# Two-sequence decoder: the second sequence's cross features in a buffer of their own, and a new order on every engine

## The diff under test

The features of the second sequence's context move from the shared buffer (banks 2 and 3 of the first sequence's probabilities) into the second sequence's room for expert products, which lies in the buffer that the first sequence's stage A used. TensorE waits for the end of that stage A before it makes them, and the first exponentials of stage B wait for one "C kv" and not for both. The first sequence keeps the shared buffer. The orders of TensorE, ScalarE, VectorE and GpSimd and the PSUM banks are all new: "A1 sc0" stands ahead of "A0 pv0", "C1 fk" behind "M0 pT", and "C1 kv" ahead of "F0 xT". Idle products are 17 in place of 19, in other places. The sums of the second layer's heads are still made by ScalarE within its exponentials. Every operation keeps its shape.

```diff
 ORDER_PE = """
-A0 k@0 | A0 q@1 | A0 sc0@2345 | A0 v@6 | A1 k@7 | A0 tt0.0@0 | A1 q@1 | A1 v@2 | A0 tt0.1@3 | A0 tt0.2@4 | A0 tt0.3@1
-A1 sc0@6750 | A0 pv0@3 | A0 rT@4 | C0 k@1 | A0 pj@2 | A1 tt0.0@4 | A1 tt0.1@3 | C0 v@6 | A1 tt0.2@7 | A0 xT@2
...
-A1 tt1.3@4 | M0 e.8@1 | A1 pv1@5 | M0 e.9@0 | A1 oT@6 | M0 e.10@2 | M0 e.11@4 | M0 e.12@3 | M0 e.13@7 | M0 e.14@5
-M0 e.15@1 | M1 xT@0 | C1 fk@6243 | M0 qkT@7 | M1 e.0@5 | M0 s@1 | M1 lg@0 | M1 e.1@6 | M0 pT@2 | M1 e.2@7 | M0 ao@1
...
-M1 e.6@5 | M1 e.7@4 | M1 e.8@0 | B0 xT@6 | M1 e.9@7 | B0 q@1 | B0 v@2 | B0 k@5 | C1 kv@4 | B0 sc@6351 | M1 e.10@4
...
-B0 pj4@6 | B1 sc@3524 | F0 xT@7 | B1 tt.0@0 | F0 r@61 | B1 tt.1@3 | F0 b.0@7 | F0 b.1@6 | B1 tt.2@5 | F0 b.2@2
...
+A0 k@0 | A0 q@1 | A0 sc0@2345 | A0 v@6 | A1 k@7 | A1 q@0 | A0 tt0.0@1 | A1 v@2 | A0 tt0.1@3 | A1 sc0@6470 | A0 tt0.2@5
+A0 tt0.3@1 | C0 k@3 | A0 pv0@5 | A0 rT@1 | A1 tt0.0@6 | A1 tt0.1@4 | A0 pj@1 | C0 v@5 | A1 tt0.2@6 | C1 k@7 | A0 xT@1
...
+M0 e.14@6 | M0 e.15@2 | M1 e.0@4 | M0 qkT@1 | M1 e.1@5 | M0 s@0 | M1 e.2@3 | M1 e.3@6 | M0 pT@2 | C1 fk@1475 | M0 ao@0
...
+M1 e.7@3 | B0 xT@1 | M1 e.8@0 | B0 q@4 | B0 v@6 | M1 e.9@2 | B0 k@7 | M1 e.10@1 | B0 sc@5302 | M1 e.11@6 | M1 e.12@7
...
+M1 o.5@3 | M1 o.6@4 | M1 o.7@0 | B0 fq@6215 | B0 nd@73 | B1 xT@4 | B1 q@0 | B1 v@6 | B1 k@2 | B0 pj4@1 | B1 sc@5470
+C1 kv@3 | F0 xT@2 | B1 tt.0@1 | F0 r@65 | F0 b.0@2 | F0 b.1@6 | B1 tt.1@4 | B1 tt.2@7 | F0 b.2@1 | B1 tt.3@0 | F0 rT@4
...
 IDLE_PE = """
-C1 k 1 | C0 fk 1 | A1 xT 1 | M0 e.9 1 | B0 nd 6 | F0 xT 6 | B1 tt.0 2 | F0 l.3 1
+A0 sc0 2 | C0 k 1 | A0 tt1.2 1 | C0 kv 1 | M1 ao 2 | B0 fq 1 | B0 nd 3 | B1 q 2
+B1 tt.0 1 | F0 b.3 1 | F0 d.0 1 | F0 b.4 1
 """
...
-                   fk=B.of_turn[0]["probs"][:, 2 * t:2 * t + 2, :].rearrange("p b (j n) -> p (b j) n", j=2))
+                   fk=(M.of_turn[1]["room"][:, 0:2 * BANK].rearrange("p (b n) -> p b n", b=2) if t else
+                       B.of_turn[0]["probs"][:, 0:2, :]).rearrange("p b (j n) -> p (b j) n", j=2))
...
                     if C.turn == 0:
                         pe.wait_ge(w_xr, 48)
+                    else:
+                        pe.wait_ge(A.x_sb[1], 1)
                     pe.wait_ge(C.k_sb, nth(C.k_sb, 1))
...
                     if S is B and B.turn == 0 and j == 0:
-                        act.wait_ge(C.kv_ps, SEQS)
+                        act.wait_ge(C.kv_ps, 1)
```

More of the change, by code:

```diff
@@ L84 @@
 ORDER_PE = """
-A0 k@0 | A0 q@1 | A0 sc0@2345 | A0 v@6 | A1 k@7 | A0 tt0.0@0 | A1 q@1 | A1 v@2 | A0 tt0.1@3 | A0 tt0.2@4 | A0 tt0.3@1
-A1 sc0@6750 | A0 pv0@3 | A0 rT@4 | C0 k@1 | A0 pj@2 | A1 tt0.0@4 | A1 tt0.1@3 | C0 v@6 | A1 tt0.2@7 | A0 xT@2
-A1 tt0.3@5 | A0 sc1@0432 | A1 rT@7 | A1 pv0@1 | C1 k@5 | A0 tt1.0@7 | C1 v@0 | A0 tt1.1@6 | A1 pj@1 | A0 tt1.2@4
-A0 tt1.3@3 | C0 fk@7021 | A0 pv1@6 | A1 xT@4 | A0 oT@3 | A1 sc1@7064 | C0 kv@2 | M0 xT@5 | A1 tt1.0@3 | M0 e.0@1
-M0 e.1@7 | M0 e.2@5 | M0 lg@2 | M0 e.3@0 | M0 e.4@6 | A1 tt1.1@3 | M0 e.5@2 | A1 tt1.2@1 | M0 e.6@3 | M0 e.7@7
@@ L90 @@
-A1 tt1.3@4 | M0 e.8@1 | A1 pv1@5 | M0 e.9@0 | A1 oT@6 | M0 e.10@2 | M0 e.11@4 | M0 e.12@3 | M0 e.13@7 | M0 e.14@5
-M0 e.15@1 | M1 xT@0 | C1 fk@6243 | M0 qkT@7 | M1 e.0@5 | M0 s@1 | M1 lg@0 | M1 e.1@6 | M0 pT@2 | M1 e.2@7 | M0 ao@1
-M1 e.3@0 | M0 o.0@2 | M0 o.1@1 | M0 o.2@4 | M0 o.3@2 | M1 e.4@1 | M0 o.4@5 | M0 o.5@4 | M0 o.6@6 | M0 o.7@7 | M1 e.5@2
-M1 e.6@5 | M1 e.7@4 | M1 e.8@0 | B0 xT@6 | M1 e.9@7 | B0 q@1 | B0 v@2 | B0 k@5 | C1 kv@4 | B0 sc@6351 | M1 e.10@4
-M1 e.11@0 | M1 e.12@7 | M1 e.13@4 | M1 e.14@6 | B0 tt.0@0 | M1 e.15@3 | B0 tt.1@2 | B0 tt.2@7 | M1 qkT@5 | B0 tt.3@4
@@ L95 @@
-B0 rT@1 | M1 s@0 | B0 pv@6 | M1 pT@3 | M1 ao@2 | B0 pj@7 | M1 o.0@5 | M1 o.1@4 | M1 o.2@1 | M1 o.3@0 | M1 o.4@3
-B0 xT4@6 | M1 o.5@2 | M1 o.6@7 | B0 q4@5 | M1 o.7@4 | B0 fq@1063 | B0 nd@27 | B1 xT@5 | B1 q@4 | B1 v@1 | B1 k@0
-B0 pj4@6 | B1 sc@3524 | F0 xT@7 | B1 tt.0@0 | F0 r@61 | B1 tt.1@3 | F0 b.0@7 | F0 b.1@6 | B1 tt.2@5 | F0 b.2@2
-B1 tt.3@4 | F0 rT@0 | B1 rT@3 | B1 pv@5 | B1 pj@4 | F0 l.0@0 | F0 b.3@3 | F0 b.4@7 | B1 xT4@1 | F0 l.1@5 | B1 q4@4
-F0 l.2@0 | B1 fq@1654 | F0 b.5@2 | F0 d.0@30 | B1 nd@16 | F0 l.3@5 | F0 l.4@4 | F0 d.1 | B1 pj4@7 | F0 d.2 | F0 d.3
@@ L100 @@
-F0 l.5@1 | F1 xT@5 | F0 d.4 | F1 r@64 | F1 b.0@2 | F1 b.1@7 | F1 b.2@1 | F0 d.5 | F1 rT@5 | F1 b.3@6 | F1 b.4@2
-F1 l.0@7 | F0 z | F1 l.1@5 | F1 l.2@1 | F1 b.5@6 | F1 l.3@4 | F1 d.0@37 | F1 l.4@2 | F1 d.1 | F1 l.5@5 | F1 d.2
-F1 d.3 | F1 d.4 | F1 d.5 | F1 z
+A0 k@0 | A0 q@1 | A0 sc0@2345 | A0 v@6 | A1 k@7 | A1 q@0 | A0 tt0.0@1 | A1 v@2 | A0 tt0.1@3 | A1 sc0@6470 | A0 tt0.2@5
+A0 tt0.3@1 | C0 k@3 | A0 pv0@5 | A0 rT@1 | A1 tt0.0@6 | A1 tt0.1@4 | A0 pj@1 | C0 v@5 | A1 tt0.2@6 | C1 k@7 | A0 xT@1
+A1 tt0.3@0 | A0 sc1@4631 | A1 rT@2 | A1 pv0@0 | A1 pj@2 | A0 tt1.0@4 | C1 v@0 | A0 tt1.1@6 | A0 tt1.2@2 | A0 tt1.3@3
@@ new lines @@
+A1 xT@4 | C0 fk@5162 | A0 pv1@3 | A0 oT@5 | A1 sc1@1634 | C0 kv@2 | M0 xT@5 | A1 tt1.0@1 | M0 e.0@5 | M0 e.1@2
+A1 tt1.1@6 | A1 tt1.2@1 | M0 e.2@3 | M0 lg@4 | M0 e.3@6 | A1 tt1.3@1 | M0 e.4@4 | M0 e.5@1 | A1 pv1@0 | M0 e.6@5
+A1 oT@2 | M0 e.7@0 | M0 e.8@3 | M0 e.9@6 | M0 e.10@2 | M0 e.11@4 | M1 xT@1 | M0 e.12@5 | M0 e.13@0 | M1 lg@3
+M0 e.14@6 | M0 e.15@2 | M1 e.0@4 | M0 qkT@1 | M1 e.1@5 | M0 s@0 | M1 e.2@3 | M1 e.3@6 | M0 pT@2 | C1 fk@1475 | M0 ao@0
+M1 e.4@2 | M0 o.0@1 | M0 o.1@0 | M0 o.2@4 | M0 o.3@7 | M0 o.4@5 | M0 o.5@1 | M0 o.6@0 | M0 o.7@4 | M1 e.5@7 | M1 e.6@5
@@ new lines @@
+M1 e.7@3 | B0 xT@1 | M1 e.8@0 | B0 q@4 | B0 v@6 | M1 e.9@2 | B0 k@7 | M1 e.10@1 | B0 sc@5302 | M1 e.11@6 | M1 e.12@7
+M1 e.13@4 | M1 e.14@1 | B0 tt.0@5 | M1 e.15@6 | B0 tt.1@7 | B0 tt.2@3 | M1 qkT@4 | B0 tt.3@0 | B0 rT@1 | M1 s@2
+B0 pv@5 | M1 pT@6 | M1 ao@7 | B0 pj@3 | M1 o.0@4 | M1 o.1@0 | M1 o.2@2 | M1 o.3@1 | B0 xT4@6 | M1 o.4@5 | B0 q4@7
+M1 o.5@3 | M1 o.6@4 | M1 o.7@0 | B0 fq@6215 | B0 nd@73 | B1 xT@4 | B1 q@0 | B1 v@6 | B1 k@2 | B0 pj4@1 | B1 sc@5470
+C1 kv@3 | F0 xT@2 | B1 tt.0@1 | F0 r@65 | F0 b.0@2 | F0 b.1@6 | B1 tt.1@4 | B1 tt.2@7 | F0 b.2@1 | B1 tt.3@0 | F0 rT@4
@@ L103 @@
+B1 rT@7 | B1 pv@0 | F0 b.3@4 | B1 pj@2 | F0 l.0@7 | F0 l.1@6 | F0 l.2@5 | B1 xT4@0 | F0 l.3@3 | B1 q4@2 | F0 l.4@7
+B1 fq@6015 | F0 b.4@2 | F0 l.5@4 | B1 nd@63 | F0 d.0@01 | F0 b.5@5 | F0 d.1 | B1 pj4@2 | F0 d.2 | F0 d.3 | F0 d.4
+F1 xT@7 | F0 d.5 | F1 r@65 | F1 b.0@3 | F1 b.1@4 | F1 b.2@2 | F1 rT@7 | F1 b.3@0 | F1 b.4@6 | F1 l.0@3 | F1 l.1@4
+F0 z | F1 l.2@2 | F1 l.3@7 | F1 d.0@53 | F1 l.4@0 | F1 l.5@1 | F1 d.1 | F1 b.5@6 | F1 d.2 | F1 d.3 | F1 d.4 | F1 d.5
+F1 z
 """
 ORDER_ACT = """
-A0 q | A0 ex0.0 | A0 ex0.1 | A0 ex0.2 | A1 q | A0 ex0.3 | A0 tp0.0 | A0 tp0.1 | A0 tp0.2 | A0 tp0.3 | A0 rc | A1 ex0.0
@@ L106 @@
[L106 to L115, removed]
+A0 q | A0 ex0.0 | A0 ex0.1 | A0 ex0.2 | A1 q | A0 ex0.3 | A0 tp0.0 | A0 tp0.1 | A0 tp0.2 | A0 tp0.3 | A1 ex0.0
@@ new lines @@
+A1 ex0.1 | A0 rc | A1 tp0.0 | A1 ex0.2 | A1 ex0.3 | A1 tp0.1 | A1 tp0.2 | C0 k | A0 qx | A1 tp0.3 | A1 rc | A0 ex1.0
+A0 ex1.1 | A0 ex1.2 | A0 tp1.0 | A0 ex1.3 | A0 tp1.1 | A0 tp1.2 | A0 tp1.3 | C0 fr.0 | C0 fr.1 | C0 fr.2 | A0 oc
+A1 qx | C0 fr.3 | A1 ex1.0 | M0 xc | A1 ex1.1 | A1 tp1.0 | A1 ex1.2 | A1 ex1.3 | M0 sq | A1 tp1.1 | A1 tp1.2
+A1 tp1.3 | M0 gx | A1 oc | M1 sq | M1 xc | M1 gx | M0 qkc | C1 k | M0 ex | M0 pc | C1 fr.0 | M0 ac | C1 fr.1 | C1 fr.2
+C1 fr.3 | B0 xc | B0 k | B0 qs | B0 ex.0 | B0 ex.1 | B0 ex.2 | B0 ex.3 | B0 tp.0 | B0 tp.1 | B0 tp.2 | M1 qkc
@@ new lines @@
+B0 tp.3 | M1 ex | B0 rc | M1 pc | M1 ac | B0 xc4 | B0 q4 | B0 fr.0 | B0 fr.1 | B0 fr.2 | B0 fr.3 | B1 xc | B1 qs
+B1 k | B1 ex.0 | F0 xc | B1 ex.1 | F0 rx | B1 ex.2 | B1 tp.0 | B1 ex.3 | B1 tp.1 | B1 tp.2 | B1 tp.3 | F0 rc | F0 b.0
+B1 rc | F0 b.1 | F0 s.0 | B1 xc4 | F0 s.1 | F0 b.2 | B1 q4 | F0 s.2 | F0 b.3 | B1 fr.0 | B1 fr.1 | B1 fr.2 | B1 fr.3
+F0 b.4 | F0 s.3 | F0 s.4 | F0 b.5 | F0 s.5 | F1 xc | F1 rx | F1 b.0 | F1 b.1 | F1 b.2 | F1 rc | F1 s.0 | F1 b.3
+F1 b.4 | F1 s.1 | F1 s.2 | F1 s.3 | F1 s.4 | F1 b.5 | F1 s.5
@@ L116 @@
 """
 ORDER_DVE = """
[L118 to L131, removed]
+A0 k | A0 mx0.0 | A0 mx0.1 | A0 mx0.2 | A0 va | A1 k | A0 mx0.3 | A0 sm0.0 | A0 sm0.1 | A0 sm0.3 | A1 mx0.0 | A0 sm0.2
@@ new lines @@
+A1 mx0.1 | A0 rr0 | A1 mx0.2 | A0 on | A1 sm0.0 | A1 mx0.3 | A0 y0 | A1 sm0.2 | A0 nm0 | A1 sm0.1 | A1 va | A1 sm0.3
+A1 rr0 | A0 mx1.0 | A0 mx1.1 | A1 on | A0 mx1.2 | A0 mx1.3 | A1 y0 | C0 v | A1 nm0 | A0 sm1.2 | A0 sm1.1 | A0 sm1.0
+A0 sm1.3 | A0 rr1 | A0 y1 | A1 mx1.0 | A0 nm1 | A1 mx1.1 | A1 mx1.2 | C0 kb | A1 mx1.3 | A1 sm1.2 | A1 sm1.1
+A1 sm1.0 | M0 rl | M0 rt | C1 v | A1 sm1.3 | A1 rr1 | M0 eg.0 | M0 eg.1 | M0 eg.2 | M0 eg.3 | A1 y1 | M0 eg.4
+M0 eg.5 | M0 eg.6 | M0 eg.7 | M0 eg.8 | M0 eg.9 | A1 nm1 | M0 eg.10 | M0 eg.11 | M0 eg.12 | M0 eg.13 | M1 rl
@@ new lines @@
+M0 eg.14 | M0 eg.15 | M1 rt | M1 eg.0 | M0 mx | M1 eg.1 | M0 rs | M0 og.0 | M0 og.1 | M0 og.2 | M0 og.3 | M0 og.4
+M1 eg.2 | M0 og.5 | M0 og.6 | M0 og.7 | M0 y | M1 eg.3 | M1 eg.4 | M0 nm | M1 eg.5 | M1 eg.6 | M1 eg.7 | M1 eg.8
```

(12 more changed lines are left out.)

## What the kernel has to compute

```python
x = _layernorm(x + _L0_attn_ref(x, ...))        # 16 heads of 16, causal, q/k/v/out projections   (stage A, first half)
x = _layernorm(x + _L0_xattn_ref(x, ctx, ctx))  # causal attention on the context, no projections   (stage A, second half)
x = _layernorm(x + _L0_ffn_ref(x, ...))         # 16 gated experts' q, k, v, one attention head,
                                                #   16 experts' output products                     (stage M)
x = _layernorm(x + _L1_attn_ref(x, ...))        # 16 heads, 4 key-value heads, causal               (stage B, first half)
x = _layernorm(x + _L1_xattn_ref(x, ctx, ctx, mask, ...))  # linear attention                       (stages C and B)
x = _layernorm(x + _L1_ffn_ref(x, ...))         # SwiGLU 704 wide with 2 of 8 rank-16 adapters      (stage F)

def _L1_xattn_ref(query, key, value, attention_mask, ...):
    k_prime = relu(einsum('bhnd,fd->bhnf', k, Wkf)) * attention_mask[:, None, :, None]   # "C fk", "C fr"
    kv = einsum('bhnf,bhne->bhfe', k_prime, v)                                           # "C kv"
    k_sum = sum(k_prime, axis=2)
    out = einsum('bhmf,bhfe->bhme', q_prime, kv) / (einsum('bhmf,bhf->bhm', q_prime, k_sum) + 1e-08)   # "B fq", "B nd"
    return out @ Wo.T + bo
```

## Where the time went without the edit

| | before |
|---|---|
| median of three runs | 179.24 us |
| the profiled execution | 179.05 us, span 177.3 us on its slowest core |
| spans of the cores | 176.2 to 177.3 us |
| granted TensorE clock, mean | 0.991 to 0.998 |
| TensorE busy | 166.0 us (94%), 1254 products' records |
| VectorE busy | 116.7 us (66%) |
| ScalarE busy | 77.5 us (44%) |
| GpSimd busy | 31.8 us (18%) |
| chain that ended last | TensorE 69%, ScalarE 13%, VectorE 11%, issue 3% |
| HBM read | 16.84 MB |

### One profiled run, no edit

The page is one execution under the profiler, slowest core; times in us unless marked ns, Lnnn a source line. Parts: engine busy times, 40 slices in busy tenths (PEclk is TensorE's granted clock), DMA queues, the critical chain, the costliest instruction groups (busy, mean ns, idle before and its releaser), DMA issues.

```text
span 177.3 us, 3461 instructions; the slowest of 8 cores (176.2 to 177.3 us)
## 1 busy us (share of the span) xinstructions
PE 166.0 (94%) x1254; PEld 120.2 (68%) x1254; DVE 116.7 (66%) x310; ACT 77.5 (44%) x255; POOL 31.8 (18%) x52
## 2 busy tenths in 40 slices
PE   6989999999999999999899989989998999999990
PEld 3767778876666566545495665467896877889760
DVE  0759999883679954499518737876765457457642
ACT  0359698868142014100126760223796463635410
POOL 1505032712100101000100001020100545202811
PEclk9999999999999999999999999999999999999998
DMA  5899999999300069900000000000000000000000
GB/s 161 194 267 323 295 313 365 309 300 307 133 5 4 0 198 343 287 22 0 2 0 4 0 0 2 4 0 0 6 0 0 4 0 0 4 0 0 0 30 30
DMA packets 6512, 17.32 MB, mean 98 GB/s; under 512 B 480, under 2 KB 4832, under 8 KB 5856
## 3 DMA queue, kind: packets, MB, share of 16 engines
q1 hardware_dynamic: 6352, 16.84, 30.8%
q10 hardware_dynamic: 144, 0.26, 0.5%
HBM read 16.84 MB, written 0.26 MB: 96 GB/s over the span
## 4 chain that ended last, share of the span: by engine, by line
PE 69%; ACT 13%; DVE 11%; issue 3%; POOL 1%; DVEq 0%
PE ps L698 20%; PE ps L560 6%; PE ps L892 5%; PE ps L729 4%; PE ps L881 4%; PE ps L567 4%; PE ps L584 4%; ACT moe_sb L992 3%; PE ps L596 3%; PE ps L607 3%; PE ps L908 3%; PE ps L911 2%; ACT attn_room L992 2%; ACT ffn_sb L992 2%; PE ps L550 2%
## 5 line engine op out<-in xcount | busy, mean ns | idle before, releaser
L698 PE MATMUL ps<-moe_sb,attn_room 128*128 128x384 f32 x64 | 22.3, 490 | 0.0
L698 PE MATMUL ps<-moe_sb,m_room 128*128 128x384 f32 x64 | 22.0, 489 | 0.0
L698 PEld LDWEIGHTS ps<-moe_sb,attn_room 128*128 128x128 f32 x64 | 11.5, 190 | 7.8 <-issue 1.7
L698 PEld LDWEIGHTS ps<-moe_sb,m_room 128*128 128x128 f32 x64 | 11.6, 190 | 6.8 <-issue 0.2
L1373 DVE SCALAR_TENSOR_TENSOR m_room<-ps,m_sm,m_room 128x384 f32<-128x384 f32 x15 | 9.1, 610 | 2.3 <-PE ps L698 1.6
L983 ACT ACTIVATE b_room<-ps 128x256 f32<-128x256 f32 x4 | 1.6, 392 | 20.5 <-PE ps L550 20.5
L1373 DVE SCALAR_TENSOR_TENSOR attn_room<-ps,m_sm,attn_room 128x384 f32<-128x384 f32 x15 | 9.2, 612 | 1.0 <-PE ps L698 0.6
L992 ACT ACTIVATE attn_room<-ps,attn_room 128x128 f32<-128x128 f32 x32 | 8.9, 417 | 2.1 <-DVE attn_room L1244 2.1
L1142 POOL TENSOR_TENSOR b_rstd<-b_ve,neg_half 128x1 f32<-128x1 f32 x4 | 2.2, 550 | 41.4 <-DVE b_ve L1234 41.4
L1002 ACT ACTIVATE attn_room<-ps 128x512 f32<-128x512 f32 x16 | 9.1, 676 | 1.3 <-PE ps L596 1.1
L992 ACT ACTIVATE ffn_sb<-ps,ffn_sb 128x128 f32<-128x128 f32 x32 | 8.7, 401 | 1.7 <-DVE ffn_sb L1244 1.7
(11 more groups left out here) (348 smaller groups left out, 384.1 us busy)
## 6 DMA issues: line engine op xcount, KB each, us to landing
moe_sb<-in_moe_qkv SPq DMA_DIRECT2D x4, 1536.0 KB, 18.2
ffn_sb<-in_ffn SPq DMA_DIRECT2D x1, 3656.0 KB, 15.6
wmo<-in_moe_o SPq DMA_DIRECT2D x1, 2048.0 KB, 32.9
cross_sb<-in_cross SPq DMA_DIRECT2D x5, 256.0 KB, 14.4
attn_sb<-in_attn SPq DMA_DIRECT2D x1, 704.0 KB, 34.1
attn_sb<-in_attn SPq DMA_DIRECT2D x2, 256.0 KB, 3.9
attn_sb<-in_attn SPq DMA_DIRECT2D x1, 384.0 KB, 7.4
attn_sb<-in_attn ACTq DMA_DIRECT2D x1, 256.0 KB, 4.2
```

The lines of the kernel that those rows point to most:

```text
L698: mm = nc.tensor.matmul(b[:, 0:3 * H0], M.xT[:, c, :], wmoe[:, g, c, j, :], start=(c == 0), stop=(c == KC - 1))
```

## On the chip

Faster: a run takes 1.3% less time than it did.

The median of four runs after the change is 176.56 us (176.29 to 177.08), against 178.67 and 179.24 us before. The ratio is 0.9873 with an interval of 0.9844 to 0.9902, so the kernel is 1.3% faster, or about 2.3 us. In many executions of the kernel before and of most experiments some cores ran at a granted clock of 0.81 to 0.87 and took 195 to 206 us; these executions are left out, and where that leaves few, kernels are compared by their middle core: the median span of all cores on dies on which every core kept a granted clock of 0.98 or more. The middle core was 176.6 us before and is 174.1 us after. On the chip on which the last two experiments ran, the kernel before had a middle core of 176.75 us, so 0.1 or 0.2 us between middle cores of different chips mean nothing. The kernel after was not run again beside the experiments.

What follows compares the result with a forecast made beforehand. The prediction took TensorE to bound the middle of the kernel. Moved product -1.7, first scores -0.2 and new waits +0.3 sum to -1.6 us on 178.9 us: 177.3 us, range 175.0 to 179.6.

Steps and rivals of the forecast that it cites:

- It stands between products that keep TensorE full: Second sequence's key-value product at 90.5 us: TensorE was said to be full around it, with 1.71 us on the chain.
- In the place of six idle products, -1.7 us: Block near 126 us: the second sequence's key-value product replaces six idle products there, for -1.7 us.
- First scores moved forward, -0.2 us: First scores moved forward were to give about a quarter of one gap of idle products: -0.2 us.
- Waits that open elsewhere, +0.3 us: Waits the new order opens elsewhere, a third of the 0.81 us gap between 80 and 90 us: +0.3 us.
- The rival: Two more 0.81 us TensorE waits for VectorE's expert sums, moved product wins nothing near 126 us: 180.5 us; no own chance.

Runs made afterwards that it cites:

- the last two experiments: Old head, new tail, expert product moved ahead of the first sequence's scores: middle core 175.35 us; kernel after with that product behind them: 175.3 us.

## Review

### Why the prediction was right on the side and short on the size

The forecast was 177.3 us with a range of 175.0 to 179.6, 1.6 us under the kernel before. Measured: 176.56 us, about 2.3 us under, ratio 0.9873 (0.9844 to 0.9902). The time lies in the range and on the side forecast, 0.7 us lower than the middle. The 1.3% is within the 2% to which 0.83 was given, but it is a gain clear of the interval, and half again what was forecast. Two steps failed. The old place of the moved product was taken for one where TensorE is the limit, and it was a filled gap, which cost the sum nothing only by luck. And the waits of the new order were put at +0.3 us, while on the whole they were closed: that is what the sum is short by.

**The main cause.** The second sequence's key-value product (1.71 us of TensorE) moved into a gap that VectorE and ScalarE set, between the second sequence's scores and its first turned probabilities, and an expert product took over the gap that it had filled. In the kernel after, undoing the move alone (with the shared memory and six idle products in the new place) took 178.10 us, 1.5 us more; the stretch from the first sequence's second-layer turn (the transpose of its normed rows, ahead of its second layer) to the second sequence's takes 33.21 us in place of 31.50, the product's whole 1.71 us. Putting only the expert product back behind the first sequence's scores opened a wait of 0.99 us for ScalarE and made the middle core (the median of the cores' spans) 1.2 us longer, 175.3 in place of 174.1 us (1.05 us by the trace). The two overlap, as each needs the other: in the order of before the move alone won 0.4 us, 0.55 us by the trace.

**"It stands between products that keep TensorE full": this step failed.** TensorE showed no idle time around the product's old place, and from that the prediction took that TensorE was the limit there. It was not. The product stood between the first sequence's keys and its scores, where ScalarE copies keys and queries. With the product moved and nothing put in its place, TensorE waited 1.08 us there, and the middle core fell from 176.6 only to 176.2 us. The term of -1.7 us came out in the kernel after only because its new order filled the place again, which the prediction did not see: that is luck.

**"In the place of six idle products, -1.7 us": right about the new place.** From the second sequence's scores to its first turned probabilities it takes 3.86 us before, 3.87 us after, 3.87 us with the six idle products simply taken out of the kernel before, and 3.91 us with the move alone. VectorE's maxima and ScalarE's exponentials set it, and a product of 1.97 us fits into it free of cost to 0.05 us. The six idle products by themselves cost nothing: without them the middle core was 176.65 us against 176.6.

**"First scores moved forward, -0.2 us": missed.** The second sequence's first scores stood ahead of the first sequence's value product before too; what is new is that they stand ahead of its last two turned probabilities. From the first sequence's first scores to the turn ahead of its experts it took 39.95 - 9.46 = 30.49 us before and 40.44 - 9.24 = 31.20 us after on the profiled cores, with the same steps in between. On seven of the eight cores it grew by 0.6 to 0.7 us, on one it was 31.26 and 31.14 us. So nothing was won there, and TensorE waits in it once 0.62 us for VectorE and once 0.51 us for ScalarE, where the longest wait before was 0.36 us. Which of the moved steps brings that was not tested. The two idle products ahead of the first scores stand on a wait that was 0.72 us and is 0.27 us.

**"Waits that open elsewhere, +0.3 us": the wrong sign, and what the sum is short by.** They open in the first layer (the 0.7 us just told) and are closed behind it, by more. The wait ahead of the first sequence's second-layer turn fell from 0.81 to 0.31 us, the one ahead of the second sequence's from 0.57 to 0.21 us. The new order of the tail, from the second sequence's second-layer turn on, won 0.3 to 0.5 us (the middle core is 176.2 us with the move alone, 175.7 us with the new orders of the tail as well; the traces give 0.3 us), by its rows largely through a feed-forward product between the second sequence's values and projection, where TensorE had waited 0.61 us for VectorE. The new head, all that stands ahead of it, then won 1.6 us, to 174.1 us, more than half of it by the expert product ahead of the scores. The forecast took nothing off for these waits, though it had listed 2.05 us of idle time between 80 and 130 us.

**The rival** was 180.5 us, through waits for VectorE's expert sums. Such a wait does exist: with the old orders up to the first sequence's cross attention, the new ones behind it, and only the expert product moved ahead of the scores, TensorE waited 0.58 us for them, and moving it won 0.35 us, not about 1. The kernel after has these sums earlier in VectorE's order, and the wait is not there.

**The shares.** In middle cores: before 176.6, the product moved 176.2, the new tail 175.7, the new head 174.1 us. The order of the steps matters for the split: taken out last, the move is worth 1.9 us of the 2.5. What the rest of the head gives was not separated by a run. The traces say this: the first layer takes 0.7 us more. From the turn ahead of the first sequence's experts to its second-layer turn it takes 45.11 us in place of 47.00; 1.29 of these 1.89 us is an expert product of the second sequence that now stands behind that turn, and 0.50 us is the shorter wait, so 0.6 us are won. From there to the second sequence's turn it takes 31.50 us in place of 31.68 with the move alone, with that expert product in it, so 1.47 us are won there: the wait of 1.08 us ahead of the scores, and most of the rest is the wait ahead of the second sequence's turn. Together that is -0.7 + 0.6 + 1.47, about 1.4 of the 1.6 us.

TensorE's busy share was 94% before and after, while 2.5 us went away. The Trainium skill (Perfetto Trace Analysis, Identifying the Most-Contended Engine) says that the busy share of matmuls is no good measure of how near the roofline a kernel is. Here the share misled for a reason of this kernel's own: 6.2 us of the busy time before were products that nobody reads.

### What to carry to other kernels

- A product that shows no idle time around it may be a filler. Before you count its whole length as a gain of moving it, ask what its successor waits for: the gain is its length less the wait that opens (here 1.71 - 1.08 us, of which 0.55 us came out), unless something else goes into its place.
- Idle products hide gaps as busy time. List where they stand, and measure from the end of the last real product to the first one that waits on another engine: that is the room for real work. Here the 3.86 us from the scores' mask to the first turned probabilities stayed, whatever filled them; without the 1.40 us of the scores themselves they leave 2.46 us, 0.38 us of which was a real turn.
- A step moved on one engine can need the other engines' orders moved with it. The expert product moved on TensorE alone gave 0.35 us; with all orders new its place was worth 1.05 to 1.2 us.

### What the runs showed of the hardware that was not expected

- With the six idle products ahead of the first sequence's feed-forward turn left out, TensorE was idle for 1.28 us, and it kept a granted clock of 1.00 in all three stretches from 120 to 150 us. The middle core was 176.65 us against 176.6 us, so the six products did nothing for the time.
